# Gated expert rows added by DMA into one table that already holds x, read back by the next stage

**Profiler page.** One profiled execution on the slowest core, in us unless ns is written; L12 is line 12 of the kernel. 1 busy time (PEld: TensorE's weight loads), 2 busy tenths in 40 slices (PEclk: granted clock), 3 DMA queues, 4 the chain that ended last, 5 costly groups with the idle time before them and its releaser, 6 DMA issues. The chain is left out here.

```text
span 742.0 us, 10445 instructions
## 1 busy us (share of the span) xinstructions
PE 508.2 (68%) x2668; PEld 383.5 (52%) x2668; DVE 386.4 (52%) x1196; ACT 287.6 (39%) x712; POOL 418.0 (56%) x444
## 2 busy tenths in 40 slices
PE   3988898985237889986159887425667469999500
PEld 3834687873125677865147555213323248888400
DVE  5773453432256999735813322168774225565218
ACT  4745343442234567643024243122544324444200
POOL 5214777772688774101076777518787617777730
PEclk9999999998558999965569999855887869999855
DMA  7260454552111121036011111153111323333239
GB/s 222 73 188 26 115 156 124 162 158 68 40 48 41 36 54 40 15 91 187 7 46 44 54 50 55 53 155 101 46 47 47 104 57 104 106 104 105 68 112 254
DMA packets 88658, 66.08 MB, mean 89 GB/s; under 512 B 10293, under 2 KB 81082, under 8 KB 88602
## 3 DMA queue, kind: packets, MB, share of 16 engines
q1 hardware_dynamic: 75738, 40.84, 19.8%
q0 software_dynamic: 11712, 24.04, 11.1%
q10 hardware_dynamic: 1152, 0.53, 0.2%
HBM read 36.63 MB, written 28.75 MB: 88 GB/s over the span
## 5 line engine op out<-in xcount | busy, mean ns | idle before, releaser
L1915 POOL DMA_INDIRECT ffn_pairs<-ffn_out,ffn_target x79 | 79.3, 1004 | 43.2 <-issue 21.0
L810 POOL DMA_INDIRECT ffn_rows<-norm_rows,core_gather_id x79 | 79.6, 1007 | 39.6 <-issue 22.3
L299 POOL DMA_INDIRECT attn_back<-ffn_out_rows,core_back_slot x64 | 65.0, 1016 | 30.3 <-issue 18.4
L1668 POOL DMA_INDIRECT expert_rows<-front_norm,front_slot_int x64 | 62.1, 971 | 25.5 <-issue 18.4
L1455 POOL DMA_INDIRECT moe_rows<-moe_rows,core_gather_id x40 | 39.0, 975 | 24.9 <-SPq L1430 13.0
L1543 ACT ACTIVATE moe_hid<-moe_hid_ps,core_b 128x320 f32<-128x320 f32 x64 | 33.3, 527 | 50.9 <-PE moe_hid_ps L1522 50.4
L907 DVE TENSOR_TENSOR ffn_hid<-ffn_gate,ffn_gu_ps 128x256 f32<-128x256 f32 (+1 forms) x40 | 16.7, 417 | 66.5 <-ACT ffn_gate L888 66.5
L1465 POOL DMA_INDIRECT moe_pairs<-moe_out,core_scatter_id x40 | 39.0, 975 | 16.1 <-issue 11.3
L2007 DVE TENSOR_TENSOR ffn_hid<-ffn_gate,ffn_gu_ps 128x256 f32<-128x256 f32 (+1 forms) x40 | 16.7, 418 | 50.9 <-ACT ffn_gate L1988 50.9
L1942 PE MATMUL ffn_gu_ps<-core_gate_up,ffn_rows_t 128*128 x158 | 42.6, 393 | 0.3 <-ACT ffn_rows_t L1981 0.3
L838 PE MATMUL ffn_gu_ps<-core_gate_up,ffn_rows_t 128*128 x158 | 41.6, 386 | 0.0
(11 more groups left out here) (275 smaller groups left out, 1362.8 us busy)
## 6 DMA issues: line engine op xcount, KB each, us to landing
ffn_rows<-expert_rows SPq DMA_DIRECT2D x79, 64.5 KB, 1.9
ffn_out_rows<-ffn_out SPq DMA_DIRECT2D x39, 128.0 KB
core_moe_w<-in_w SPq DMA_DIRECT2D x8, 512.0 KB
moe_pairs<-core_zero SPq DMA_DIRECT2D x4, 1024.0 KB, 5.6
front_pair<-moe_pairs SPq DMA_DIRECT2D x8, 512.0 KB, 4.5
last_pair<-ffn_pairs SPq DMA_DIRECT2D x8, 512.0 KB, 7.1
core_x<-in_x SPq DMA_DIRECT2D x8, 256.0 KB, 5.1
norm_rows<-front_norm SPq DMA_DIRECT2D x8, 256.0 KB, 2.3
```

Source lines behind the costliest of these rows:

```text
L299: pool.indirect_dma_start(out=self.got[j % self.depth][:, k, b, :], out_offset=None, in_=self.rows, in_offset=bass.IndirectOffsetOnAxis(ap ...
L810: pool.indirect_dma_start(out=rows[i % ring][:, h, :], out_offset=None, in_=core.norm_rows, in_offset=bass.IndirectOffsetOnAxis(ap=core.ga ...
L1668: pool.indirect_dma_start(out=core.expert_rows, out_offset=bass.IndirectOffsetOnAxis(ap=slot_int[:, j, g:g + 1], axis=0), in_=norm[j % rin ...
L1915: pool.indirect_dma_start(out=core.ffn_pairs, out_offset=bass.IndirectOffsetOnAxis(ap=target[:, n:n + 1], axis=0), in_=out[q % deep][:, h, ...
```

**Starting point.**

| what | value |
|---|---|
| median of three executions | 746.75 us |
| profiled execution, its span | 742.0 us |
| TensorE matmul, weight load | 68%, 52% of the span |
| VectorE, ScalarE, GpSimd | 52%, 39%, 56% |
| mixture, 385 to 478 us: TensorE, GpSimd, VectorE busy | 77.5, 67.8, 27.2 of 93 us |
| third front, 500 to 590 us: TensorE, GpSimd, VectorE busy | 57.4, 70.1, 57.7 of 90 us |
| last sum: VectorE busy at L341, waiting for `last_pair` | 18.2 us, 21.6 us |
| HBM read, written | 36.63, 28.75 MB |

**Reference program.**

```python
def moe(x, router_W, router_b, W1, b1, W2, b2):     # x: 4096 tokens x 128, E = 8, CAPACITY = 640
    topk_probs, topk_idx = jax.lax.top_k(softmax(x @ router_W + router_b), 2)
    topk_probs = topk_probs / topk_probs.sum(axis=-1, keepdims=True)
    for eid in range(E):
        idx = jnp.nonzero((topk_idx == eid).reshape(-1), size=CAPACITY, fill_value=n * 2)[0]
        tok, choice = idx // 2, idx % 2              # the first 640 choices of this expert
        h = gelu(x[tok] @ W1[eid] + b1[eid]) @ W2[eid] + b2[eid]
        out = out.at[tok].add(gate[:, None] * h)     # gate = topk_probs[tok, choice]
...
x = x + attention(rmsnorm(x))
x = x + moe(rmsnorm(x))
x = x + 0.5 * ffn(layernorm(x))
```

**Change tried.**

- `moe_rows` gets two more columns, the two gates of the token; the ranking stage now works the gates out first, and stores them there.
- Rows lie in another order: in `moe_rows` and the new `moe_sums` a partition's 32 tokens are together, in `norm_rows` the four rows of a step and a partition, in `ffn_pairs` its eight.
- The mixture adds the attention's output to x at its start and stores x in `moe_sums`. VectorE picks the gate of each gathered row (three small operations for an expert) and multiplies the result rows by it on their way from PSUM.
- The scatters add to `moe_sums` (`compute_op=ALU.add`). The one of an expert waits until all of the expert before have landed, since both may add to one row; the first waits for the stores of x.
- 640 rows behind the tokens take the empty places; these alone are cleared, by one store at attention's first step.
- The third front loads a step of x from `moe_sums`; its eight multiply-additions for each step are gone.

```diff
@@ -88,6 +90,12 @@
+def token_numbers():
...
+    b, j = np.divmod(np.arange(TILES), SEQ_TILES)
+    return (P * j[None] + np.arange(P)[:, None]) * BATCH + b[None]
...
 def constants():
@@ -99,12 +107,12 @@
     c["part"] = p[:, None]
-    c["empty_row"] = 2 * TOKENS + P * np.arange(MOE_TILES)[None] + p[:, None] - ID_SHIFT
+    c["empty_row"] = TOKENS + CAP_TILES * p[:, None] + np.arange(MOE_TILES)[None] % CAP_TILES - ID_SHIFT
     c["expert_base"] = np.tile(CAPACITY * np.arange(MOE_EXPERTS), (P, 1))
...
     c["restart9"] = np.tile((np.arange(FFN_EXPERTS * GROUPS) % GROUPS) != 0, (P, 1))
-    c["codes"] = P * np.arange(2 * TILES)[None] + p[:, None]
+    c["codes"] = np.concatenate([2 * token_numbers() + k for k in range(2)], axis=1)
     c["own_row"] = (P * np.arange(2 * PAIRS)[None] + p[:, None]) % TOKENS - ID_SHIFT
@@ -318,9 +325,9 @@
     def __init__(self, s, rows, gates, depth):
-        self.steps = rows[0:2 * TOKENS, :].rearrange("(k b j p) d -> j p (k b) d", p=P, j=SEQ_TILES, k=2)
+        self.steps = rows[0:2 * TOKENS, :].rearrange("(j p n) d -> j p n d", p=P, j=SEQ_TILES)
         self.gates, self.depth = gates, depth
-        self.got = [s.sb(f"pair{k}", [P, 2, BATCH, D]) for k in range(depth)]
+        self.got = [s.sb(f"pair{k}", [P, BATCH, 2, D]) for k in range(depth)]
         self.arrived = [s.sem(f"pair_arrived{k}") for k in range(depth)]
@@ -428,7 +435,7 @@
             bias_split, bias_stored = s.sem("bias_split"), s.sem("bias_stored")
-        rows = core.norm_rows.rearrange("(b j p) d -> j p b d", p=P, j=S)
+        rows = core.norm_rows.rearrange("(j p b) d -> j p b d", p=P, j=S)
@@ -633,6 +643,9 @@
                 load(sp)
+            if capacity:
+                sp.wait_ge(gates_ready, 1)
+                sp.dma_start(core.moe_rows[:, D:].rearrange("(p t) k -> p t k", p=P), core.moe_gates[:]).then_inc(core.gates_stored, 16)
...
@@ -663,6 +676,10 @@
                 nc.vector.tensor_tensor(apart[:], core.tops[:, 1, :], core.tops[:, 0, :], ALU.subtract).then_inc(apart_ready, 1)
+                vec.wait_ge(odds_done, 1)
+                link(nc.vector.tensor_scalar(whole[:], odds[:], 1.0, None, ALU.add))
+                link(nc.vector.reciprocal(core.moe_gates[:, :, 0], whole[:]))
+                nc.vector.tensor_tensor(core.moe_gates[:, :, 1], odds[:], core.moe_gates[:, :, 0], ALU.mult).then_inc(gates_ready, 1)
             vec.wait_ge(core.rank_loaded, 16 * 2)
@@ -735,9 +747,8 @@
                 nc.vector.tensor_tensor(core.gather_id[:, 0:tiles], target[:], own[:], ALU.add)
-                nc.vector.tensor_scalar(second[:], second[:], 0.0, float(TOKENS), ALU.not_equal, ALU.mult)
+                nc.vector.tensor_scalar(second[:], second[:], 0.0, None, ALU.not_equal)
                 link(nc.vector.scalar_tensor_tensor(taken[:], taken[:], 0.0, core.c("empty_row"), ALU.is_equal, ALU.mult))
-                link(nc.vector.tensor_tensor(target[:], target[:], second[:], ALU.add))
                 nc.vector.tensor_tensor(core.scatter_id[:, 0:tiles], target[:], taken[:], ALU.add)
@@ -1040,7 +1051,7 @@
         r2_stored = [s.sem(f"r2_stored{k}") for k in range(2)]
-        rows = core.moe_rows.rearrange("(b j p) d -> j p b d", p=P, j=S)
+        rows = core.moe_rows[:, 0:D].rearrange("(p b j) d -> j p b d", p=P, j=S)
         four = lambda ap: ap.rearrange("p (a c) n -> p a c n", c=2)
...
@@ -1050,12 +1061,9 @@
                 sp.dma_start(rows[j], r2[j % 2][:]).then_inc(r2_stored[j % 2], 16)
-                if j >= S - 4:
-
-                    k = j - (S - 4)
-                    sp.dma_start(core.moe_pairs[k * TOKENS // 2:(k + 1) * TOKENS // 2, :].rearrange("(a p) d -> p a d", p=P),
-                                 core.zero[:].unsqueeze(1).to_broadcast([P, TILES // 2, D])).then_inc(blanked, 16)
-            sp.wait_ge(blanked, 16 * 4)
+                if j == 0:
+                    sp.dma_start(core.moe_sums[TOKENS:TOKENS + CAPACITY, :].rearrange("(p t) d -> p (t d)", p=P), core.zero[:]).then_inc(blanked, 16)
+            sp.wait_ge(blanked, 16)
             for k in range(2):
@@ -1441,7 +1452,16 @@
             s.sem(n) for n in ("turned", "turn_copied", "hid_done", "gelu_done", "out_done", "out_kept", "returned", "out_copied"))
+        gate_step, gate_ready, x_ready, x_stored = (s.sem(n) for n in ("gate_step", "gate_ready", "x_ready", "x_stored"))
         units = [(c, h) for h in range(2) for c in range(HID_CHUNKS)]
+        sums = core.moe_sums[0:TOKENS, :].rearrange("(p b j) d -> b p (j d)", p=P, b=BATCH)
...
+        @block.sync
+        def _(sp):
+            for b in range(BATCH):
+                sp.wait_ge(x_ready, b + 1)
+                sp.dma_start(sums[b], core.x[:, b, :, :].rearrange("p j d -> p (j d)")).then_inc(x_stored, 16)
...
         assert half <= parts[0][1] * P and back_parts[0][1] * P <= half
@@ -1450,6 +1470,7 @@
                     pool.wait_ge(turned, 2 * (e - 1))
+                    pool.wait_ge(gate_ready, e - 1)
                 for t in range(CAP_TILES):
...
@@ -1458,15 +1479,21 @@
             def scatter(e):
+                if e == 0:
+                    pool.wait_ge(x_stored, 16 * BATCH)
+                else:
...
+                    pool.wait_ge(stored[(e - 1) % 2], 16 * CAP_TILES * ((e + 1) // 2))
                 for k, (lo, hi) in enumerate(back_parts):
...
                         pool.indirect_dma_start(
-                            out=core.moe_pairs, out_offset=bass.IndirectOffsetOnAxis(ap=core.scatter_id[:, n:n + 1], axis=0),
-                            in_=out[e % 2][:, t, :], in_offset=None,
+                            out=core.moe_sums, out_offset=bass.IndirectOffsetOnAxis(ap=core.scatter_id[:, n:n + 1], axis=0),
+                            in_=out[e % 2][:, t, :], in_offset=None, compute_op=ALU.add,
                         ).then_inc(stored[e % 2], 16)
+            pool.wait_ge(core.gates_stored, 16)
             gather(0)
@@ -1562,31 +1589,49 @@
+            def gates(e):
...
+                here = slice(e * CAP_TILES, (e + 1) * CAP_TILES)
+                if e >= 1:
+                    vec.wait_ge(gate_ready, e)
+                for k, (lo, hi) in enumerate(parts):
+                    vec.wait_ge(arrived[e % 2][k], 16 * (hi - lo) * (e // 2 + 1))
+                nc.vector.tensor_tensor(share[:, 0, :], rows[e % 2][:, :, D], first[:, here], ALU.mult)
+                link(nc.vector.tensor_tensor(share[:, 1, :], rows[e % 2][:, :, D + 1], core.second[:, here], ALU.mult))
+                nc.vector.tensor_tensor(gate[e % 2][:], share[:, 0, :], share[:, 1, :], ALU.add).then_inc(gate_ready, 1)
...
             def copy_out(e):
+                vec.wait_ge(gate_ready, e + 1)
                 for k, (lo, hi) in enumerate(back_parts):
...
                         vec.wait_ge(stored[e % 2], 16 * CAP_TILES * (e // 2))
-                    nc.vector.tensor_copy(out[e % 2][:, lo:hi, :], t_ps[k][:, 0:(hi - lo) * D].rearrange("p (t d) -> p t d", d=D)
-                                          ).then_inc(out_copied, 1)
-
+                    nc.vector.tensor_tensor(out[e % 2][:, lo:hi, :], t_ps[k][:, 0:(hi - lo) * D].rearrange("p (t d) -> p t d", d=D),
+                                            spread(gate[e % 2][:, lo:hi], D), ALU.mult).then_inc(out_copied, 1)
...
+            link = Linked(vec, gate_step)
+            for b in range(BATCH):
+                nc.vector.tensor_tensor(core.x[:, b, :, :], core.x[:, b, :, :], core.a1[:, b, :, :], ALU.add).then_inc(x_ready, 1)
+            link(nc.vector.tensor_scalar(first[:], core.second[:], 0.0, None, ALU.is_equal))
             copy_turned(0)
+            gates(0)
             for e in range(MOE_EXPERTS):
-                nc.vector.tensor_tensor(core.x[:, :, e, :], core.x[:, :, e, :], core.a1[:, :, e, :], ALU.add)
                 if e >= 1:
...
                 keep(e, 1)
+                if e + 1 < MOE_EXPERTS:
+                    gates(e + 1)
             copy_out(MOE_EXPERTS - 1)
-def front_scatter(nc, core, tag, combine, shared):
+def front_scatter(nc, core, tag, shared):
@@ -1632,7 +1677,7 @@
         scattered = [s.sem(f"scattered{k}") for k in range(ring)]
-        back = PairRows(s, *combine, depth=4)
+        sums = core.moe_sums[0:TOKENS, :].rearrange("(p b j) d -> j p b d", p=P, j=S)
...
@@ -1644,9 +1689,9 @@
             for j in range(S):
-                back.load(sp, j)
+                sp.dma_start(core.x[:, :, j, :], sums[j]).then_inc(core.x_loaded[j], 16)
                 if j == 0:
-                    sp.wait_ge(back.arrived[0], 16)
+                    sp.wait_ge(core.x_loaded[0], 32)
...
@@ -1732,7 +1777,7 @@
                 xj = core.x[:, :, j, :]
-                back.add(nc, vec, xj, j)
+                vec.wait_ge(core.x_loaded[j], 32)
                 for b in range(BATCH):
@@ -2119,10 +2165,10 @@
     core.ffn_out_rows = nc.dram_tensor("ffn_out_rows", [FFN_TILES * P, D], F32, kind="Internal").ap()
```

(40 more changed lines are left out.)

**Effect.** New time over old: 1.032, so slower.

The changed kernel takes 769.69 us (median of four executions, 769.0 to 770.22) where the kernel before took 747.1 us beside it: ratio 1.032, 95% interval 1.0283 to 1.0358. It is slower by 3.2%. The profiled execution spans 768.2 us, the one of before 742.0 us: the traces differ by 26.2 us, the medians by 22.6. Of the ten executions of the kernel with plain writes further down two, 746.3 and 748.63 us, count as slow: its median of 743.27 us is over all ten (742.5 us without the two), its ratio over the other eight.

What follows compares the result with a forecast made beforehand. The prediction took GpSimd to pace the mixture's eight experts, with 40 gathers and 40 scatters of 975 ns. Its terms, -2 + 0.5 + 1 + 4 - 4 - 2 - 0.3, gave -2.8 us, so 744 us, range 736 to 759.

Steps and rivals of the forecast that it cites:

- The step that failed: Mixture's middle experts: a gather of five tiles (6.4 us) outlasts a landing (2.2 us), so waiting scatters lose nothing.
- The rival: Mixture's adding rows cost DMA engines three times 112 ns; GpSimd loses about 3 us per expert, 768 us; any slowdown over 0.5%: 0.30.
- The waits of the last two experts: Mixture's end: no gather lies between, so scatter 7 waits for a landing and additions land later, together +4 us.
- The mixture's opening: Mixture's start: the stores of x share the DMA engines with the first gathers, +1 us.
- The third front: Third front: only the first step's additions of 2.31 us are on the path; with half the first load's bytes, -4 us.
- The last sum: Kernel's end: VectorE waits 21.6 us for the pairs; rows of 4 KB in place of 512 bytes give -2 us.
- The zeros: Attention's end: one store of 0.3 MB, issued long before, replaces four of 1 MB of zeros, -2 us.
- The ranking: Ranking stage: its scan waits for the exponential and three small operations, +0.5 us; the gates' store lands before ranking ends.
- the stores of the first mixture's front: Stores of phase 1: they give 0.3 us, counted as -0.3 us.

Runs made afterwards that it cites:

- the kernel with plain writes: The changed kernel with the addition alone taken out of the mixture's 40 scatters, which write over what lies there: 743.27 us, ratio 0.9957 to the kernel before.
- the one with a table for each expert: The changed kernel, scatters still adding, each expert into its own table without waiting for the one before; third front loads the first only: 760.63 us, ratio 1.0194.

**Why the prediction was wrong.**

**The main cause of the outcome.** An indirect scatter that adds keeps GpSimd busy for 1,565 ns, a plain one of the same rows for 975 ns, and GpSimd paces the mixture. The 40 scatters make 23.6 us. GpSimd's waits for landings add 2.3 us, so 39 intervals of 0.59 us and these waits make 25.3 us of the 25.4 us by which the stretch from first to last scatter grew. With the addition alone taken out of the changed kernel it took 743.27 us in place of 769.69; with the addition alone put into the kernel before, that took 768.3 us where it took 744.51 without.

**The step that failed.** The prediction had GpSimd pace the eight experts with 40 gathers and 40 scatters of 975 ns, and then said that in the middle "nothing is lost". It priced an adding scatter by its landing alone and took its issue to be that of a plain one. No row of before had an adding DMA, so this price was assumed, for the one engine that had no slack. What the term should have been: 0 us was forecast, 23.0 us came (39 x 590 ns), and an expert takes GpSimd 15.8 us, not 12.7. How little slack there was could be seen before: from the first to the last scatter, in 83 us, GpSimd waited for VectorE 0.78 and 1.18 us, ahead of the last two experts, and never else. The first of the two, from the trace before:

```profile
464.81 0.97 POOL L1465 DMA_INDIRECT moe_pairs<-moe_out,core_scatter_id  x1 [0.78 <-DVE moe_out L1570]
```

**The rival came to 768 us by another way.** The strongest case named for a slower kernel had each adding row cost its DMA engine three times the queue's mean of 112 ns a packet, so that the landing outlasts the gather between two scatters. The landing is 3.3 us, the gather between takes 6.4 us, and the trace shows a wait for a landing only at the last two of the seven experts that could have one, where no gather lies between. That its time is near the measured one is chance. Its base was wrong too, since it took a packet for a row: a plain scatter of 128 rows is 32 packets on the mean, an adding one 144. That the DMA engines have more to do did come true. From first to last scatter the queue took 16.2% of the 16 engines' time, with additions 33.1%:

```profile
q0 software_dynamic: 2048, 4.20, 16.2%
```

```profile
q0 software_dynamic: 6416, 4.22, 33.1%
```

The first line is of before, from 394 to 478.2 us, the second of the changed kernel, from 397 to 507 us. By these figures I estimate 3.4 us of engine time for a plain DMA and 12.5 us for an adding scatter, or 0.8 us on each of 16 engines. That is less than the 1.86 us from one issue to the next, so the engines keep up, and GpSimd goes on setting the pace.

**The waits of the last two experts: right, mis-sized.** Forecast were 4 us, for waits and later landing together. The waits were 2.29 and 1.99 us in place of 0.78 and 1.18, so 2.3 us more, and the landing is 1.1 us longer: 3.4 us. With the same order but plain writes the waits were 1.57 and 1.53 us. Of the wait itself the Trainium skill, DMA: Bandwidth & Descriptors, Rules for kernel authors, says that an accumulate reads its destination and writes it later, and that a write between is lost, so that the earlier DMA's semaphore has to be waited for. No run here leaves it out on a shared row.

**The mixture's opening: right in sign, too small.** Forecast was +1 us for the gathers beside the stores of x. From first gather to first scatter it took 25.1 us, not 22.1: +3.0 us. The first two gathers took 1.54 and 1.88 us where they had taken 1.06 and 0.96, while VectorE added the attention's output to x for 4.63 us in one go: +1.4 us. This was not in the sum. Before, one later gather had been slow instead (1.44 us), so all 15 gathers ahead of the first scatter took 0.9 us longer; the other 2.1 us are GpSimd's wait for the first results, 5.00 us and not 2.91, behind gathers of which the slowest took 5.0 us to land, not 3.2. The changed kernel with plain writes and the one with a table for each expert have the same opening and show it as well (25.6 and 26.2 us); the kernel before with adding scatters, which lacks it, does not (22.1 us).

**The third front: right, the gain smaller where it meets the end of the mixture.** Forecast were 4 us, for one step's additions of 2.31 us and half the bytes of the first load. From GpSimd's last scatter of the mixture to its first in the front it took 21.1 us, not 23.5; with the landing of 1.1 us more taken off, the front gave 3.5 us. The reason given also held: where the second step's additions of 2.31 us are gone, VectorE's wait for its load grew from 0.37 to 1.56 us and the one for the first logits from 2.91 to 3.90 us, so those additions had been hidden.

**The last sum: right, mis-sized.** 2 us were forecast from rows of 4 KB; the two waits for pairs fell from 21.6 to 20.3 us, and the stretch to the end by 1.2 us.

**The zeros: right in the wait, not to be read in the time.** 2 us were forecast for 3.9 MB of zeros less. The wait behind the barrier of attention fell from 2.92 to 0.79 us, 2.1 us. The three kernels with this part of the change have 0.79, 0.89 and 0.60 us there, the two without it 2.92 and 2.94. Yet the first gather began at 371.9 us, not 372.1: in this execution attention's last choice had ended 1.85 us later. The executions of five kernels have the first gather between 367.6 and 375.0 us, so 2 us can't be read in the time.

**The ranking: right, small.** +0.5 us were forecast for three small operations put ahead of its scan. From the ranking's first operation to the scan it took 1.72 us, not 1.46, so +0.26 us; since the operations are gone from behind the scan, it was 18.26 us to the first gather, before 18.21. The 4,096 small pieces of the gates landed in 7.5 us, before the ranking ended, as forecast. The 0.3 us that were forecast for the stores of the first mixture's front lie within the spread ahead of the first gather.

**What all else is worth.** With the addition undone and everything else of the change kept the kernel took 743.27 us, 0.9957 of the kernel before with an interval from 0.9912 to 1.0001. So the other parts together bring at most about 1%, and that they bring anything isn't shown. A stretch that the forecast left alone, from the front's first scatter to the last one of the third layer, took 212.4 to 213.8 us in the three kernels with these parts and 210.7 and 212.0 us in the two without; whether that is theirs or spread is open. The forecast sum of -2.8 us, 744 us, is near that kernel's time; it left out the one term that decides.

**What to carry to other kernels.**

Before an engine's instruction is given a new feature, ask which engine paces the stage, and price the feature on that engine: here 0.59 us of issue on each of 40 DMAs outweighed 4 MB of zeros, 2 MB of loads and 64 vector operations that were taken away elsewhere. Those had slack for the most part; what came of them was 3.5 us in the third front, 2.1 us at the zeros and 1.2 us at the end, less 3.0 us in the mixture's opening. A DMA has three prices, the issue on its engine, the packets on the DMA engines and the time to landing, and where no row shows one of them for the new form, that is the term to put the wide range on. By these numbers an addition moved into a scatter costs its full issue in a loop of back-to-back issues; where GpSimd has that much idle time for each expert it should be free, which no run here shows.

**What the runs showed of the hardware.**

- An indirect scatter of 128 rows of 512 bytes into HBM is 32 packets on the mean (11,712 for the program's 366 indirect DMAs), the same with an addition 144, and the issue 0.59 us longer. It is longer with nothing queued ahead as well: the first adding scatter, 5.00 us after the last gather's issue, took 1.63 us, so a backlog is not the reason. That the packets are is likely, but no run separates the two. In the Trainium skill, DMA: Bandwidth & Descriptors, Anatomy of one DMA, descriptor generation is called "small, variable", and many descriptors may be emitted before their cost shows. By this an adding scatter would have been issued in about the time of a plain one; the traces differ, with 1,565 ns against 975.
- A gather of rows of 520 bytes took 1,000 ns (a mean with the two slow ones of the opening; 963 ns without them), of 512 bytes 975 ns: a row slightly over 512 bytes costs GpSimd nothing that can be seen.
- Two gathers were issued in 1.54 and 1.88 us beside VectorE's additions with both inputs in SBUF, and in 1.06 and 0.96 us without them. The Trainium skill, SBUF — State Buffer, Who interferes with whom, says that a VectorE instruction with two SBUF inputs contends with GpSimd's reads of SBUF; this agrees in kind. The stores of x started in the same time, but the kernel before, which has none, shows a slow gather beside such an addition too, 1.44 us where its neighbours took 0.95:

```profile
380.93 0.68 DVE L1576 TENSOR_TENSOR core_x<-core_x,core_a 128x512 f32<-128x512 f32 x1
```

```profile
381.00 1.44 POOL L1455 DMA_INDIRECT moe_rows<-moe_rows,core_gather_id  x1 [0.30 <-issue]
```

- TensorE was granted less clock once it had to wait for GpSimd. Its busy time, granted clock (PEclk, as a share of 2.4 GHz) and the rest from first to last scatter, before and then after, in the view of windows (engines in the order PE, PEld, DVE, ACT, POOL):

```profile
394.00:478.00 84.00, 68.52 (x281) 47.69 (x279) 23.99 (x47) 27.41 (x52) 62.99 (x65) 0.96 0.16 51
```

```profile
397.00:506.30 109.30, 77.60 (x278) 52.71 (x276) 22.21 (x58) 26.96 (x52) 86.12 (x65) 0.82 0.33 39
```

The granted clock fell from 0.96 to 0.82, a mean of stretches at 2.4 and at 1.2 GHz, and the second product's matmuls took 515 ns on the mean, not 444. In the first 9.3 us of the stretch TensorE was busy throughout and was granted 1.00; in the next 15.7 us it was busy 12.2 and was granted 0.78. TensorE was busy 71% of the stretch, before 82%. This is a result of the slower pace and no cause of it: between these two scatters GpSimd never waited more than its usual 0.3 us for TensorE or VectorE.
